# One core, a fused mixer and three cross attentions: one list of segments for all engines becomes a list for each engine, with finer segments placed anew

## The edit

ORDER becomes ORDERS, a list for each of TensorE (PE), ScalarE (ACT), VectorE (DVE) and GpSimd (POOL). Segments are cut finer: the projections (y_proj 0 to 5), the scans (y_scan 0 to 7) and their products (y_p 0 to 7), keys and values of attentions 2 and 3, the MLPs in quarters, and each norm in its statistics and its scaling. The small tiles of the norms exist once for each stream. On VectorE the last scan round stands behind attention 2, shift and mixes of the second norm behind attention 3, and x5 3 and 4 behind attention 1. The ReLU of kk no longer asks for a table ahead of it. TensorE waits for the values (v1, v2, v3) only at the first step that uses them. The operations themselves are the same.

```diff
-
-ORDER = [
-    "x_turn2", "y_norm", "x_qkv1", "y_turn", *steps_of(1, 0, 1), "y_shift", *steps_of(1, 2, 3), "y_maa",
-    *steps_of(1, 4, 4), "y_x5 0", *steps_of(1, 5, 5), "y_x5 1", *steps_of(1, 6, 6), "y_x5 2", *steps_of(1, 7, 7),
-    "y_proj 0", "y_x5 3", *steps_of(1, 8, 9), "y_x5 4", *steps_of(1, 10, 11), "x_half1", *steps_of(1, 12, 12),
-    "y_proj 1", *steps_of(1, 13, 13), "x_out1", "y_proj 2", "x_kv2", "x_turn3", "y_rep 0", "x_q2", "y_proj 3",
-    *steps_of(2, 0, 1), "y_rep 1", "y_p 0", *steps_of(2, 2, 3), "y_col 0", "y_rep 2", "y_p 1", *steps_of(2, 4, 4),
-    "y_col 1", "y_rep 3", *steps_of(2, 5, 6), "y_p 2", *steps_of(2, 7, 7), "y_bonus", *steps_of(2, 8, 8), "x_half2",
-    "x_out2", "y_p 3", "y_col 2", "y_col 3", "x_turn4", "y_mean", "x_fc", "y_var", "x_proj", "y_gate", "x_kc3",
-    "x_turn5", "y_wo", "x_qkv3", *steps_of(3, 0, 2), "y_turn2", *steps_of(3, 3, 4), "y_mix_k", *steps_of(3, 5, 6),
-    "y_mix_r", *steps_of(3, 7, 11), "x_half3", *steps_of(3, 12, 13), "x_out3", "y_rk", "x_turn6", "y_kv", "x_m1",
-    "x_m2",
-]
+def parts_of(segment, first=0, last=3):
+
+    return [f"{segment} {k}" for k in range(first, last + 1)]
+
+
+
+ORDERS = {
+    "PE": [
+        "x_turn2", "x_qkv1", "y_turn", *steps_of(1, 0, 4), "y_maa", "y_x5 0", *steps_of(1, 5, 7), "y_x5 1",
+        "y_x5 2", *steps_of(1, 8, 8), "y_proj 0", *steps_of(1, 9, 9), "y_x5 3", "y_x5 4", *steps_of(1, 10, 10),
+        "x_half1", *steps_of(1, 11, 13), "x_out1", "y_proj 1", "y_proj 2", "x_k2", "y_proj 3", "y_proj 4",
+        *parts_of("x_v2", 0, 1), "x_turn3", "y_rep 0", "x_q2", "y_proj 5", *steps_of(2, 0, 0), "y_rep 1",
+        *steps_of(2, 1, 2), "y_rep 2", "y_col 0", *steps_of(2, 3, 4), "y_col 1", "y_rep 3", *steps_of(2, 5, 7),
+        "y_bonus", *steps_of(2, 8, 8), "x_half2", "x_out2", "y_col 2", "y_col 3", "x_turn4", "y_mean",
+        *parts_of("x_fc", 0, 3), *parts_of("x_proj", 0, 2), "y_var", "x_proj 3", "x_kc3", "x_turn5", "x_k3",
+        "y_wo", "x_q3", *parts_of("x_v3", 0, 1), "y_turn2", *steps_of(3, 0, 10), "x_half3",
+        *steps_of(3, 11, 13), "x_out3", "y_kk", "y_rr", "x_turn6", "y_kv", *parts_of("x_m1", 0, 3),
+        *parts_of("x_m2", 0, 3),
+    ],
+    "ACT": [
+        "x_turn2", "y_norm", "x_qkv1", "y_turn", *steps_of(1, 0, 3), "y_maa", *steps_of(1, 4, 10), "y_proj 0",
+        *steps_of(1, 11, 13), "x_out1", "y_proj 1", "x_norm1", "y_proj 2", "y_proj 3", "y_proj 4", "x_k2",
+        *parts_of("x_v2", 0, 1), "y_rep 0", "x_turn3", "y_proj 5", "x_q2", "y_rep 1", *steps_of(2, 0, 0),
+        "y_rep 2", *steps_of(2, 1, 5), "y_rep 3", *steps_of(2, 6, 8), "x_out2", "x_turn4", "y_mean",
+        *parts_of("x_fc", 0, 3), "y_var", "y_gate", "x_turn5", "x_k3", "x_q3", "y_wo", *parts_of("x_v3", 0, 1),
+        "y_turn2", *steps_of(3, 0, 13), "x_out3", "y_kk", "y_rr", "x_turn6", *parts_of("x_m1", 0, 3),
+    ],
+    "DVE": [
+        "x_turn2", "y_norm", "y_norm1", *steps_of(1, 0, 3), "y_shift", *steps_of(1, 4, 4), "y_x5 0",
+        *steps_of(1, 5, 9), "y_x5 1", "y_x5 2", *steps_of(1, 10, 13), "y_x5 3", "y_x5 4", "x_out1", "x_norm1",
+        "x_norm2", "y_rep 0", "y_scan 0", "y_ruk", "y_scan 1", "y_silu", *steps_of(2, 0, 1), "y_rep 1",
+        "y_scan 2", "y_scan 3", *steps_of(2, 2, 3), "y_rep 2", "y_scan 4", *steps_of(2, 4, 4), "y_scan 5",
+        *steps_of(2, 5, 8), "y_rep 3", "y_scan 6", "y_scan 7", "y_bonus", "x_out2", "x_norm3", "y_att",
+        "y_mean", "y_var", "x_proj", "y_gate", "y_wo", "y_norm2", "x_k3", *steps_of(3, 0, 13), "y_turn2",
+        "y_mix_k", "y_mix_r", "x_out3", "x_norm4", "y_kv", "x_m2",
+    ],
+    "POOL": [
+        "x_turn2", "x_qkv1", "y_x5 0", "y_x5 1", "y_x5 2", "y_x5 3", "y_x5 4", "x_k2", "y_p 0", "y_p 1", "x_q2",
+        "y_p 2", "y_p 3", "y_p 4", "y_p 5", "y_p 6", "y_p 7", "x_fc", "x_k3", *steps_of(3, 1, 1),
+        *steps_of(3, 3, 3), "x_out3", "y_kk",
+    ],
+}
...
-        def run(engine, segments, counts=(), fresh=None):
+        def run(engine, order, segments, counts=(), fresh=None):
 
             def tile(x, y):
                 if fresh is not None:
                     fresh()
-                for segment in ORDER:
+                for segment in order:
                     kind, part = (segment.split() + [None])[:2]
                     j = x if kind[0] == "x" else y
-                    if j is not None and kind in segments:
+                    if j is not None:
                         segments[kind](j) if part is None else segments[kind](j, int(part))
...
-            def y_p(j, r):
-
+            def y_p(j, n):
+
+                r, k = n // SCANS, n % SCANS
                 c = ROUNDS[r][0]
                 pool.wait_ge(*taken(j, "r"))
-                for k in range(SCANS):
-                    pool.wait_ge(sig["scanned"], nth(j, "scanned", r * SCANS + k + 1))
-                    v = scan[r % 2][:, k * DD:(k + 1) * DD, :, 0:L]
-                    pool.tensor_tensor(v, v, by_seq(rT[:, c])[:, None].to_broadcast([P, DD, NB, L]), ALU.mult)\
-                        .then_inc(sig["p"], 1)
-
-            def y_rk(j):
+                pool.wait_ge(sig["scanned"], nth(j, "scanned", n + 1))
+                v = scan[r % 2][:, k * DD:(k + 1) * DD, :, 0:L]
+                pool.tensor_tensor(v, v, by_seq(rT[:, c])[:, None].to_broadcast([P, DD, NB, L]), ALU.mult)\
+                    .then_inc(sig["p"], 1)
+
+            def y_kk(j):
...
+                elif part == 3:
                     whole(j, ("v",), vT[:])
+                elif part == 4:
                     whole(j, ("r",), rT[:])
                 else:
...
-            def y_rk(j):
-                table(GELU_TANH)
+            def y_kk(j):
                 whole(j, ("kk",), kkT[:], ACT.Relu)
+
+            def y_rr(j):
+                table(TANH_EXP, GELU_TANH)
                 whole(j, ("rr",), rr_tok, ACT.Tanh, src=by_block(bank("rr")[:]), scale=0.5)
...
             def x_att1(j, part):
-                if part == 0:
+                if part == LAG_PV:
                     pe.wait_ge(*taken(j, "v1"))
                 attention(j, 1, part, score1, value1)
...
-            def norm(j, src, dst, stream, nth_norm, eps, rms=False, scale=None, shift=None):
-
+            def norm(j, src, dst, stream, eps, rms=False, scale=None):
...
                 if scale is not None:
                     for t in range(NP):
-                        ins = dve.scalar_tensor_tensor(out=dst[:, t], in0=src[:, t], scalar=mv[:, t, 0:1], in1=scale,
-                                                       op0=ALU.subtract, op1=ALU.mult)
+                        ins = dve.scalar_tensor_tensor(out=dst[:, t], in0=src[:, t], scalar=mv[stream][:, t, 0:1],
+                                                       in1=scale, op0=ALU.subtract, op1=ALU.mult)
                     ins.then_inc(done, own.one())
-                    dve.wait_ge(done, own.so_far(j))
+
+            def normed(j, src, dst, stream, nth_norm, rms=False, shift=None):
+
+                own = own_x if stream == "x" else own_y
+                if shift is not None:
+                    dve.wait_ge(sig[own.name], own.so_far(j))
                 dve.wait_ge(sig[f"rstd_{stream}"], nth(j, f"rstd_{stream}", nth_norm))
                 for t in range(NP):
-                    if scale is not None:
-                        ins = dve.scalar_tensor_tensor(out=src[:, t], in0=dst[:, t], scalar=rstd[:, t:t + 1], in1=shift,
-                                                       op0=ALU.mult, op1=ALU.add)
+                    if shift is not None:
+                        ins = dve.scalar_tensor_tensor(out=src[:, t], in0=dst[:, t], scalar=rstd[stream][:, t:t + 1],
+                                                       in1=shift, op0=ALU.mult, op1=ALU.add)
                     elif rms:
-                        ins = dve.tensor_scalar(dst[:, t], src[:, t], rstd[:, t:t + 1], None, ALU.mult)
+                        ins = dve.tensor_scalar(dst[:, t], src[:, t], rstd[stream][:, t:t + 1], None, ALU.mult)
                     else:
-                        ins = dve.tensor_scalar(dst[:, t], src[:, t], mv[:, t, 0:1], rstd[:, t:t + 1],
+                        ins = dve.tensor_scalar(dst[:, t], src[:, t], mv[stream][:, t, 0:1], rstd[stream][:, t:t + 1],
                                                 ALU.subtract, ALU.mult)
                     ins.then_inc(sig[f"z_ready_{stream}"], 1)
...
-                for k in range(SCANS):
-                    dve.wait_ge(*taken(j, "vrep", r, k))
-                    line = scan[r % 2][:, k * DD:(k + 1) * DD].rearrange("p d b t -> p (d b t)")
-                    dve.tensor_tensor_scan(line, decay[:, c].rearrange("p d b t -> p (d b t)"), line, 0.0, ALU.mult, ALU.add)\
-                       .then_inc(sig["scanned"], 1)
-
-            def y_col(j, r):
-                if r == len(ROUNDS) - 1:
-                    dve.wait_ge(*taken(j, "bon"))
-                    dve.wait_ge(*full(j, "att"))
```

(126 more changed lines are left out.)

136 lines of the change are left out of this document (67 added, 69 removed).

## The program it belongs to

```python
# x: [64, 64, 256], ctx: [64, 64, 256], float32
def L0(x, ctx, ...):                     # mixer with a scan over 64 tokens
    xn = _ln(x, ln1_w, ln1_b)
    sx = _token_shift(xn, ctx[:, 1])
    xxx = tanh((xn + sx * maa_x) @ maa_w1)
    xxx = matmul(xxx by 5 groups, maa_w2)
    x5 = xn[:, :, None] + sx[:, :, None] * (maa_stack + xxx)
    w = exp(-exp(time_decay + tanh(x5[:, :, 1] @ decay_w1) @ decay_w2))
    r, k, v = x5[3] @ Wr.T, x5[0] @ Wk.T, x5[2] @ Wv.T
    g = silu(x5[4] @ Wg.T)
    def step(s, rkvw):
        a = k_t[:, :, :, None] * v_t[:, :, None, :]
        out = einsum('bhk,bhkd->bhd', r_t, u * a + s)
        return a + w_t[:, :, :, None] * s, out
    att = group_norm_by_head(scan(step, s0, ...)) * gn_w + gn_b
    x = x + att * g @ Wo.T
    xn2 = _ln(x, ln2_w, ln2_b)           # second norm
    sx2 = _token_shift(xn2, ctx[:, 0])   # its shift
    xk, xr = xn2 + sx2 * ffn_maa_k, xn2 + sx2 * ffn_maa_r   # its mixes
    return x + sigmoid(xr @ ffn_Wr.T) * (square(relu(xk @ ffn_Wk.T)) @ ffn_Wv.T)

x = L0(x, ctx)
x = layer_norm(gqa(x, ctx, mask) + x)                # attention 1, 32 heads of 8
x = x + mha(layer_norm(x), ctx)                      # attention 2, 16 heads of 16
x = x + gelu(layer_norm(x) @ fc_w + fc_b) @ proj_w + proj_b
# L3(ctx, x): queries from x, keys and values from both, attention 3
y = mha(q of x, kv of concat(ctx, x), mask) + x
out = gelu(rmsnorm(y, w) @ mlp_w1 + mlp_b1) @ mlp_w2 + mlp_b2 + x
```

## The kernel as it stood

| | before |
|---|---|
| time, median of 3 runs | 2726.96 us (2725.39 to 2731.61) |
| profiled execution, its time | 2712.12 us |
| its span | 2710.4 us |
| TensorE matmuls busy | 2277.1 us (84%) |
| VectorE busy | 1331.5 us (49%) |
| ScalarE busy | 1190.6 us (44%) |
| GpSimd busy | 670.8 us (25%) |
| ScalarE table loads | 131, 168.1 us, 1283 ns each |
| softmax maximum, VectorE | 320, 683 ns each |
| softmax subtraction, VectorE | 320, 691 ns each |
| two scans of round 0 of one tile, VectorE | 3.37 us |
| shift of the second norm, VectorE, one tile | 0.69 us |
| its two mixes, VectorE, same tile | 0.87 and 1.93 us |

### One profiled run, no edit

One profiled execution on the slowest core, in us unless ns is written; L12 is line 12 of the kernel. 1 busy time (PEld: TensorE's weight loads), 2 busy tenths in 40 slices (PEclk: granted clock), 3 DMA queues, 4 the chain that ended last, 5 costly groups with the idle time before them and its releaser, 6 DMA issues.

```text
span 2710.4 us, 44893 instructions
## 1 busy us (share of the span) xinstructions
PE 2277.1 (84%) x15620; PEld 1562.3 (58%) x15620; DVE 1331.5 (49%) x2611; ACT 1190.6 (44%) x2492; POOL 670.8 (25%) x557
## 2 busy tenths in 40 slices
PE   4688978888888888988888888888888889888877
PEld 3356655565566555655565566655665566556645
DVE  2463454536545464454635545464454644545442
ACT  2344534435444444434444444444444445344343
POOL 3231221313212231231312213132131312213111
PEclk8699999899998989999899998999989899898989
DMA  6000000000000000000000000000000000000000
GB/s 171 13 6 5 17 5 17 1 5 16 5 17 1 15 7 5 17 5 15 3 5 17 5 17 1 13 9 5 17 5 13 5 5 17 5 17 1 3 2 5
DMA packets 82574, 34.76 MB, mean 13 GB/s; under 512 B 61892, under 2 KB 81640, under 8 KB 82408
## 3 DMA queue, kind: packets, MB, share of 16 engines
q1 hardware_dynamic: 80676, 30.85, 4.4%
q10 hardware_dynamic: 1732, 1.27, 0.2%
HBM read 27.91 MB, written 4.19 MB: 12 GB/s over the span
## 4 chain that ended last, share of the span: by engine, by line
PE 44%; issue 28%; DVE 18%; ACT 5%; POOL 4%; DVEq 1%; ACTq 0%; POOLq 0%
PE bank L1054 18%; DVE mx L1665 5%; PE bank L1403 5%; DVE scan L1604 3%; PE bank L1107 3%; PE bank L1279 3%; DVE probs L1669 2%; PE bank L1436 2%; PE bank L1347 2%; DVE scan L1597 2%; PE bank L1205 2%; PE bank L1323 2%; PE bank L1076 2%; POOL b_tok L688 1%; PE bank L1285 1%
## 5 line engine op out<-in xcount | busy, mean ns | idle before, releaser
L920 ACT ACTIVATE probs<-probs 128x512 f32<-128x512 f32 x320 | 201.3, 629 | 396.0 <-DVE probs L1669 396.0
L728 POOL TENSOR_TENSOR arena<-arena,head 128x512 f32<-128x512 f32 (+1 forms) x128 | 172.3, 1372 | 658.6 <-ACT arena L797 386.9
L1205 PE MATMUL bank<-ident,probs 128*128 128x128 f32 x1280 | 237.7, 315 | 84.8 <-ACT probs L920 60.6
L1205 PEld LDWEIGHTS bank<-ident,probs 128*128 128x128 f32 x1280 | 163.7, 158 | 245.6 <-issue 131.5
L1665 DVE TENSOR_REDUCE mx<-bank 128x8 f32<-128x512 f32 (+1 forms) x320 | 218.7, 683 | 169.7 <-PE bank L1323 84.5
L703 POOL TENSOR_TENSOR scan<-scan,rT 128x512 f32<-128x512 f32 x128 | 205.2, 1623 | 220.2 <-DVE scan L1604 220.2
L797 ACT ACTIVATE probsT<-bank 128x512 f32<-128x512 f32 x320 | 188.2, 588 | 156.4 <-PE bank L1205 156.3
L1669 DVE TENSOR_TENSOR probs<-bank,mx 128x512 f32<-128x512 f32 x320 | 221.1, 691 | 25.8
L1656 DVE TENSOR_TENSOR b_tok<-bank,b_tok 128x512 f32<-128x512 f32 x64 | 44.2, 691 | 367.1 <-PE bank L1403 278.5
L776 ACT ACT_TABLE_LOAD x131 | 168.1, 1283 | 14.5 <-issue 12.2
L990 ACT ACTIVATE arena<-bank,vec 128x256 f32<-128x256 f32 x256 | 107.5, 471 | 146.1 <-PE bank L1054 145.9
(11 more groups left out here) (234 smaller groups left out, 4267.0 us busy)
## 6 DMA issues: line engine op xcount, KB each, us to landing
Kaug<-in_mask_Bx1xSxS_ff SPq DMA_DIRECT2D x64, 128.0 KB, 2.5
x_tok<-in_x SPq DMA_DIRECT2D x16, 256.0 KB, 2.7
ctx_tok<-in_ctx SPq DMA_DIRECT2D x16, 256.0 KB, 2.7
out<-b_tok SPq DMA_DIRECT2D x16, 256.0 KB, 2.2
m_w<-in_L_xattn_mlp_w SPq DMA_DIRECT2D x2, 1024.0 KB
fc_w<-in_L_xattn_fc_w SPq DMA_DIRECT2D x1, 1024.0 KB
proj_w<-in_L_xattn_proj_w SPq DMA_DIRECT2D x1, 1024.0 KB
crow<-in_ctx SPq DMA_DIRECT2D x32, 4.0 KB
```

Of the source, the lines that this page charges most:

```text
L728: pool.tensor_tensor(block_keys(layer, p, c, of_pair), src[:, :, None, :].to_broadcast(shape), head4[:, None, :, None].to_broadcast(shape) ...
L920: act.activation(slot, slot, ACT.Exp).then_inc(sig[f"exp{layer}"], 1)
L1205: ins = pe.transpose(bank("T", layer, n)[:, m * P:(m + 1) * P], probs[n % 3][:, m * P:(m + 1) * P], ident[:])
```

## Forecast, written ahead of the run

TensorE bounds the kernel, busy 2277.1 of 2710.4 us. Terms 1.5 + 3 + 1.4 + 0.5 = 6.4 us a tile, times 16 tiles 102 us, give 2625 us; 15 us given back makes 2640 us, range 2575 to 2705.

## On the chip

The kernel now needs 6.3% less time.

The new kernel takes 2553.34 us (median of 4 runs, 2551.93 to 2560.2) where the kernel before took 2726.18 us in the same sessions: ratio 0.9374, 95% interval 0.9343 to 0.9405. The forecast was 2640 us in a range of 2575 to 2705, so the direction was right and the gain about half of the measured one. The work is nearly the same: 15620 matmuls and 2611 VectorE instructions in both. ScalarE has 30 instructions more, all of them table loads (161 against 131, 206.6 us against 168.1).

What follows compares the result with a forecast made beforehand.

Steps and rivals of the forecast that it cites:

- Only waits and the clock can move the time: Whole kernel: no work is removed, so only TensorE's waits and their effect on its clock can change the time.
- Attention 2 gains 1.5 us a tile: Around attention 2: the last scan round fills VectorE's 1.94 us wait for the projection before norm 3, 1.5 us a tile.
- earlier state copies with later waits for the values give 0.5 us: Earlier copies of state and later waits for the values together give some 0.5 us a tile.
- TensorE's wait for gT, the mixer's gate, would stay: Around attention 2: the wait for gT, up to 3.5 us, stays, as what it depends on keeps its order.
- Attention 3 gains 3 us a tile: Attention 3: shift and mixes leave VectorE's softmax steps, saving TensorE's 2.14 us wait and part of the slow stretch, 3 us.
- The ReLU without a table load, 1.4 us a tile: ReLU no longer behind a 1.28 us table load, taking most of TensorE's 26.9 us wait for kT: 1.4 us a tile.
- Things given back, 15 us: New waits cost 15 us: x5 0 right behind its own tanh, the bonus product waiting for the last round's first products.

## Review

### Why the prediction was right in direction and half the size

The main cause: each engine works through its own list in order, and at a few places an engine stood behind something that it did not need yet. The new lists take these waits out, and TensorE's clock, which fell behind some of them, stays up (0.965 granted instead of 0.927). The kernel needs 10.8 us a tile less, 5.1 of it in attention 2 and 3.1 in attention 3. With the old places put back in the new kernel for the last scan round, the state copies and the bonus factor (attention 2) and for the second norm's transposes, shift and mixes (attention 3), it took 2676.41 us beside 2737.17 for the kernel before, a ratio of 0.9783 instead of 0.9374: these places carry 0.041 of the 0.063 gained.

The forecast was 2640 us, 87 us too much. Its steps, each with what was measured:

- **Only waits and the clock can move the time: right in the main.** TensorE has the same matmuls, and its busy time fell from 2277.1 to 2167.0 us with the higher clock. One part of it was neither: pairs of matmuls that now run side by side, below.
- **Attention 2 gains 1.5 us a tile, from the last scan round that fills a wait of VectorE, and earlier state copies with later waits for the values give 0.5 us: the step that failed.** The stage gained 5.1 us. The placing itself was undervalued: with the round alone put back into attention 2, the wait ahead of the third norm returned (1.94 us and more) and the stage grew by 2.5 us (2589.99 us in all, ratio 0.951). And the largest single part stood in the term of 0.5 us: ScalarE copied the initial state of scan rounds 1 and 2 (0.3 us each) only behind an exponential, and VectorE waited 1.00 and 0.99 us for it. With these copies alone put back behind the exponentials the new kernel took 2601.19 us, ratio 0.953, 43 us or 2.7 us a tile more: 2 us are the two waits, and the rest goes with TensorE's clock, which was lower in that stage (0.870 against 0.949 in the traces). The same two copies alone moved ahead in the old kernel made it 27 us faster (ratio 0.9899, 0.9849 to 0.9949). Both waits stood in the trace of the kernel before, on VectorE, the busiest engine of that stretch, and the prediction did not list them. The single prices overlap: with the state copies, the last scan round and the place of the bonus factor all put back, the stage grew by 4.5 us, not by their sum of 7.4.
- **TensorE's wait for gT, the mixer's gate, would stay, as what it depends on keeps its order: wrong.** It went from 48.6 us in all to 2.6. Several things moved. Before, a GpSimd addition ran beside the first of the two scans ahead of gT, which took 2.23 us; now it takes 1.23. The bonus factor takes 1.78 instead of 2.64 us between the scans. ScalarE copies the state rows of round 0 ahead of a transposed norm and no longer behind it, so VectorE begins 0.5 us sooner after TensorE's first product. And TensorE comes to the place later, as it now waits 1.6 us for qT first: a good part of the old wait has only changed its name. With the bonus factor behind both scans again the wait for gT did not return, and the time was not to be told from the new kernel's (2559.9 us, ratio 0.9376); with all placings of attentions 2 and 3 put back it did not return either, so the other changes keep it away without them. These were not tested apart.
- **Attention 3 gains 3 us a tile, as shift and mixes leave the softmax steps: right size, the cause only in part.** It gained 3.1. But with shift and mixes alone back among the softmax steps the stage grew by 0.6 us only (2564.71 us, ratio 0.9399). With the second norm's transposes and their copies late as well, and attention 2 as of old, it was back at 33.13 us of 33.08: VectorE, in its order, waited 1.70 us for the copy that ScalarE made late, the next exponentials came late, TensorE waited 1.80 us and ran at half its clock. The wait of 1.70 us stands ahead of the shift in the trace of the kernel before too. What costs is the shift that waits for a late copy in front of softmax steps; the new kernel moved both, and no run moved the copy alone. The size came out right as it was taken from TensorE's wait for exponentials and the slow transposes behind it. The cause given, shift and mixes by their own durations, is worth 0.6 us: these fit mostly into VectorE's idle time.
- **The ReLU without a table load, 1.4 us a tile: in line with the traces.** TensorE's wait for kT fell from 26.9 to 5.5 us, 1.3 us a tile, and the stage from ffn_Wk on gained 1.7. The new kernel has two table loads a tile more, 38 us of ScalarE's time in all, and that stage got shorter in spite of it. No run isolates the edit.
- **Things given back, 15 us: near in sum, wrong in place.** The one stage that grew is that from fc to q of attention 3, by 0.7 us a tile or 11 us, nearly all of it TensorE's new wait for the transposed input of attention 3. The two that the prediction named are not it: the tanh behind x5 0 is waited for no longer than before (12.8 us in all against 15.8), and the new wait for the bonus product, 19.1 us in all, lies in attention 2, whose stage got shorter.
- **Not foreseen at all: attention 1's stage, 1.6 us a tile.** The clock was full in both (0.998 and 1.000) and the time without a matmul no shorter (5.0 and 5.5 us a tile); TensorE's busy time in the stage fell by 2.1 us, the paired matmuls told of below. No kernel was run with the pairs apart, so this rests on the two traces.

What attention 2 gained beyond the 2 us forecast, 3.1 us a tile or 50 us, and attention 1's 26 us are most of the 87.

On the clock, the windows of 3 us behind the waits showed 0.50 of full speed, 1.2 of 2.4 GHz, with mixed ones of 0.86 and 0.91 ahead of them. The Trainium skill, page "TensorE: Matmul & The Clock Gate", section "What's actually happening", describes a gate that sets the clock by how busy the array has been, and which activity opens. The traces agree: with the late state copies, two waits of 1.0 us lengthened the stage by 4.1 us in the traced execution. But it is no law: with the late bonus factor, 0.9 us more on VectorE lengthened the stage by 0.8 us, at a clock of 0.926 against 0.949.

### What to carry to other kernels

Where one engine is the limit of a stretch, list every idle bracket in its own timeline there, also those of 1 us, and ask for each what the awaited engine did first; the 0.3 us copies behind an exponential cost 43 us here and nothing to move. A small operation that waits for a late input can be dearer than its duration if others queue behind it: look for its producer's place before its own. Price a wait on the way to TensorE with the clock behind it, by the granted clock of the next windows. And price each place alone and all together: what one costs depends on which other waits are left (27 us in the old kernel, 43 us in the new one, for the same two copies).

### What the runs showed of the hardware

**Small matmuls side by side.** The five x5 products use 32 rows of the array each. Before, each stood alone between other work; now two pairs stand back to back, the two of a pair in different quarters of the rows. Before, one x5 product; after, two of them, then the first matmuls of the other pair:

```profile
1449.43 1.12 PE L1107 MATMUL bank<-scan,maa_w 32*128 32x256 f32 x4
```

```profile
1360.90 1.14 PE L1145 MATMUL bank<-scan,maa_w 32*128 32x256 f32 x8
...
1365.60 0.48 PE L1145 MATMUL bank<-scan,maa_w 32*128 32x256 f32 x1
1365.61 0.48 PE L1145 MATMUL bank<-scan,maa_w2g 32*128 32x256 f32 x1
1365.92 0.37 PE L1145 MATMUL bank<-scan,maa_w 32*128 32x256 f32 x1
1365.93 0.37 PE L1145 MATMUL bank<-scan,maa_w2g 32*128 32x256 f32 x1
```

Eight take the time of four, and in the second pair the starts lie 0.01 us apart. In windows over attention 1 of one tile, all 20 matmuls of this line together kept TensorE busy for 5.62 us before and 3.40 us after. The Trainium skill, page "TensorE: Matmul & The Clock Gate", section "Part 3: Packing small matmuls — row/col tiling", describes small matmuls that run at the same time when each has its own 32-row tile of the array. The trace agrees.

**VectorE beside GpSimd.** In the kernel before, the 15 scans that ran beside a GpSimd addition took 2.24 us in the mean, the other 113 took 1.26 us. The bonus factor, with two inputs from SBUF and the same operation in all kernels, took 932 ns a piece in the new kernel, where a scan stands behind it, and 1360 ns in the old one, where all of it ran beside GpSimd's products by r. GpSimd's products went from 1623 to 1416 ns. With the old placings back in the new kernel the factor took 1367 and the products 1522 ns. The mixes, of the same shape, take 0.87 us for two alone and 1.93 us for two of which the first runs beside a GpSimd addition (1.53 and 0.47 us). The Trainium skill, page "SBUF — State Buffer", section "Who interferes with whom", says that an instruction of VectorE with two SBUF inputs contends with one of GpSimd that reads SBUF. The durations agree.
